# Two query groups' tokens transposed inside pass two, V behind the keys, the tail's FFN in the scores' banks

**Profiler page.** The page is one execution under the profiler, slowest core; times in us unless marked ns, Lnnn a source line. Parts: engine busy times, 40 slices in busy tenths (PEclk is TensorE's granted clock), DMA queues, the critical chain, the costliest instruction groups (busy, mean ns, idle before and its releaser), DMA issues.

```text
span 3203.7 us, 43190 instructions; the slowest of 8 cores (3191.7 to 3203.7 us)
## 1 busy us (share of the span) xinstructions
PE 3091.6 (97%) x14378; PEld 1389.3 (43%) x14378; DVE 1550.5 (48%) x2248; ACT 1066.8 (33%) x1656; POOL 1219.2 (38%) x969
## 2 busy tenths in 40 slices
PE   7799999999999599999999999999999999999997
PEld 2244444444444244444444444444444444444443
DVE  5446787777774144444433333333333355554553
ACT  4344888888885111111111111111111111111111
POOL 3534888888884100011111111111111254444443
PEclk9899999999999799999999999999999999999999
DMA  9953777666656745456656666556665665666654
GB/s 286 311 205 75 151 161 160 145 142 139 141 123 108 172 100 128 119 137 156 151 136 154 149 163 165 135 148 149 163 164 150 150 149 141 142 141 142 138 137 101
DMA packets 673228, 482.60 MB, mean 151 GB/s; under 512 B 584794, under 2 KB 585050, under 8 KB 673008
## 3 DMA queue, kind: packets, MB, share of 16 engines
q1 hardware_dynamic: 605168, 246.18, 37.6%
q0 software_dynamic: 67840, 233.65, 24.2%
HBM read 234.66 MB, written 109.05 MB: 107 GB/s over the span
## 4 chain that ended last, share of the span: by engine, by line
PE 92%; DMA 2%; SPq 2%; DVE 1%; ACT 1%; issue 1%; POOL 0%; DVEq 0%; ACTq 0%; POOLq 0%
PE PS L608 28%; PE PV L623 28%; PE EP L311 7%; PE PY L512 7%; PE PZ L311 7%; PE PF L311 7%; PE EP L591 3%; DMA xr<-x 2%; PE G L350 2%; SPq L1419 1%; PE rot L350 1%; PE PZ L498 1%; PE PY L516 1%; PE rot L378 1%; PE Mq L591 1%
## 5 line engine op out<-in xcount | busy, mean ns | idle before, releaser
L608 PE MATMUL PS<-KT,qT 128*128 128x512 bf16 x4096 | 908.9, 380 | 9.0 <-ACT P L1152 9.0
L623 PE MATMUL PV<-V,PT 128*128 128x512 bf16 x4096 | 904.9, 379 | 0.0
L608 PEld LDWEIGHTS PS<-KT,qT 128*128 128x128 bf16 x4096 | 401.8, 98 | 495.6 <-issue 15.5
L623 PEld LDWEIGHTS PV<-V,PT 128*128 128x128 bf16 x4096 | 400.5, 98 | 483.5
L896 DVE TENSOR_REDUCE mxs<-PS 128x1 f32<-128x1024 f32 x256 | 313.6, 1225 | 536.3 <-PE PS L608 536.3
L1303 POOL DMA_DIRECT2D sc_z<-zs x96 | 51.7, 539 | 951.3 <-PE PS L608 870.6
L1152 ACT ACTIVATE P<-PS,nb 128x2048 bf16<-128x2048 f32 x128 | 250.0, 1953 | 455.7 <-DVE nb L908 455.6
L1147 ACT ACTIVATE al<-nb,nb 128x1 f32<-128x1 f32 x96 | 28.3, 295 | 885.4 <-DVE nb L911 885.4
L512 PE MATMUL PY<-WrT,xnT 128*128 128x512 bf16 x1024 | 233.8, 382 | 0.0
L311 PE MATMUL PZ<-W_dd,xnT 128*128 128x512 bf16 x1024 | 231.5, 379 | 1.3 <-DVE Cs L818 1.3
L311 PE MATMUL PF<-W_eff,xn2T 128*128 128x512 bf16 x1024 | 231.5, 379 | 0.0
(11 more groups left out here) (169 smaller groups left out, 3450.9 us busy)
## 6 DMA issues: line engine op xcount, KB each, us to landing
xr<-x SPq DMA_DIRECT2D x128, 512.0 KB, 5.0
sc_z<-zs POOLq DMA_DIRECT2D x96, 512.0 KB, 4.5
zl<-sc_z POOLq DMA_DIRECT2D x96, 512.0 KB, 5.8
qT<-sc_qT POOLq DMA_DIRECT2D x128, 256.0 KB, 4.8
sc_x<-x SPq DMA_DIRECT2D x64, 256.0 KB, 3.0
sc_xn<-xn3b SPq DMA_DIRECT2D x128, 128.0 KB, 3.4
V<-sc_xn POOLq DMA_DIRECT2D x64, 256.0 KB, 7.2
x2l<-sc_x POOLq DMA_DIRECT2D x32, 512.0 KB, 6.1
```

The source lines that it names most:

```text
L608: ins = t.matmul(PS[:, b * 512:(b + 1) * 512], qT[m % 3][:, c, :], KT[r % 2][:, 4 * b:4 * b + 4, c, :], start=(c == 0), stop=(c == 7))
L623: ins = t.matmul(PV[:, h * 512:(h + 1) * 512], PT[n % 2][:, j, :], V[r % 2][:, j, h * 512:(h + 1) * 512], start=(j == 0), stop=(j == 15))
```

**Old kernel.**

| what | us |
|---|---|
| median of three runs | 3208.3 |
| lowest run | 3202.04 |
| the profiled execution's own time | 3205.26 |
| its span (slowest core) | 3203.7 |
| TensorE busy | 3091.6 (97%) |
| ScalarE busy | 1066.8 (33%) |
| VectorE busy | 1550.5 (48%) |
| GpSimd busy | 1219.2 (38%) |

**Task.**

```python
x = x + attn_a(layernorm(x))   # proj = x @ W_proj.T -> delta, Bs, Cs, residual
                               # delta = softplus(delta @ W_delta.T + b_delta)
                               # dA = exp(delta*A)*B ; dB = cumsum(delta*B, axis=1)
                               # y = dA*sum(x*Cs) + dB*sum(Cs) + residual*D
x = x + ffn(layernorm(x))      # h @ W.T + b + h @ (up_aux @ lora_up @ lora_down @ down_aux).T
x = x + attn_b(layernorm(x))   # softmax(q @ k.T / 32) @ v, over 8192 tokens, width 1024
x = x + ffn(layernorm(x))      # same weights
```

**Patch.** The tokens of query groups 0 and 1 are transposed in iterations NT-7 to NT-4 of pass two, two tiles in each; `qo0` and `xqT` change places in SBUF for it. The keys of chunk 0 are spread 5, 6, 5 over the last three iterations. GpSimd loads V's chunk 0 only after these keys have landed. The first three score tiles read their queries from `qo[0]` in SBUF. Group 1's eight blocks are made in `EP` in iterations -2 and -1, with the bias added on VectorE. The last five FFN products (q >= 27) go to the first two banks of `PS`.

```diff
-    xqT = [qa.new(f"xqT{p}", [128, 8, 512], BF16) for p in range(2)]
-    qo = [qa.new(f"qo{p}", [128, 4, 8, 128], BF16) for p in range(2)]
+    qo0 = qa.new("qo0", [128, 4, 8, 128], BF16)
+    xqT = [qa.new(f"xqT{p}", [128, 8, 512], BF16) for p in range(2)]
+    qo = [qo0, qa.new("qo1", [128, 4, 8, 128], BF16)]
...
+    def ffn_out(q):
+        return EP[:, :] if q < NQ - 5 else PS[:, 0:1024]
...
-        for v in range(16):
+        for v in range(8):
...
         def scores(m):
-            landed(t, qT_ld, m)
+            if m < 3:
+                t.wait_ge(q_cp, 8)
+                lhs = qo[0][:, m, :, :]
+            else:
+                landed(t, qT_ld, m - 3)
+                lhs = qT[m % 3]
...
         def project(q):
-                t.wait_ge(ot_v, q - 1)
+                t.wait_ge(ot_v, min(q - 1, NQ - 5))
...
         def ffn(q):
             landed(t, xn4T_ld, q)
-            t.wait_ge(x3_v, min(q + 2, NQ))
+            if q < NQ - 5:
+                t.wait_ge(x3_v, q + 2)
+            else:
+                t.wait_ge(ex_s, NS)
             if q > 0:
                 t.wait_ge(ot_v, q)
-            product(t, EP, lambda k: xn4T[q % 2][:, k, :], halves(W_eff), f2_mm)
+            product(t, ffn_out(q), lambda k: xn4T[q % 2][:, k, :], halves(W_eff), f2_mm)
...
-            if 0 <= n < 12:
+            if n < 12:
                 for v in range(16 + 4 * n, 20 + 4 * n):
...
     def gpsimd_queries(g):
-        for j in range(16):
-            load_v(g, 0, j)
         g.wait_ge(c_done, 1)
         g.wait_ge(c2_done, 1)
         load_xo(g, 0)
         load_xo(g, 1)
+        g.wait_ge(KT_ld[0], 256)
+        for j in range(16):
+            load_v(g, 0, j)
         store_q(g, 0)
-        load_qT(g, 0)
-        load_qT(g, 1)
-        load_qT(g, 2)
-        store_q(g, 1)
+        load_qT(g, 3)
...
-            if 0 <= n < 12 and n % 2 == 1:
+            if -1 <= n < 12 and n % 2 == 1:
                 store_q(g, 2 + n // 2)
...
     def sync_pass2(y):
+            if n in (NT - 7, NT - 5):
+                j = (n - NT + 7) // 2
+                y.wait_ge(u1_v, NT - 4 + 2 * j)
+                for p in range(2):
+                    y.wait_ge(xn3_st[p], 32 * 4 * (j + 1))
+            if NT - 7 <= n < NT - 3:
+                for i in range(2):
+                    flip_query(y, (n - NT + 7) // 2, 2 * ((n - NT + 7) % 2) + i)
...
-                flip_queries(y, 0)
-            for j in {NT - 2: range(0, 4), NT - 1: range(4, 10), NT: range(10, 16)}.get(n, ()):
+            for j in {NT - 2: range(0, 5), NT - 1: range(5, 11), NT: range(11, 16)}.get(n, ()):
                 flip_keys(y, 0, j)
-            if n == NT:
-                flip_queries(y, 1)
...
     def sync_queries(y):
-        y.wait_ge(y_mm, NT)
         flip_queries(y, 2)
-        flip_queries(y, 3)
...
-            if n in (2, 4, 6, 8):
+            if n in (0, 2, 4, 6, 8):
                 flip_queries(y, n // 2 + 3)
```

More of the change, by code:

```diff
@@ L607, in scores @@
                 for c in range(8):
-                    ins = t.matmul(PS[:, b * 512:(b + 1) * 512], qT[m % 3][:, c, :],
+                    ins = t.matmul(PS[:, b * 512:(b + 1) * 512], lhs[:, c, :],
                                    KT[r % 2][:, 4 * b:4 * b + 4, c, :], start=(c == 0), stop=(c == 7))
@@ L617, in values @@
             if n == 0:
-                t.wait_ge(q_cp, 16)
+                t.wait_ge(q_cp, 8)
             else:
@@ L647, in tensor_attention @@
                 scores(n + 2)
-            if 0 <= n < 12:
+            if n < 12:
                 for v in range(16 + 4 * n, 20 + 4 * n):
-                    if v < 18:
-                        t.wait_ge(q_cp, 16)
+                    if v < 10:
+                        t.wait_ge(q_cp, 8)
                     else:
@@ L888, in queries_out @@
             v.wait_ge(q_mm, u + 1)
-            if e == 0:
+            if e == 0 and j >= 2:
                 landed(v, q_st, j - 2)
@@ L970, in out_add @@
                 landed(v, o_st, q - 2)
-            v.tensor_add(ot[q % 2][:, :], EP[:, :], x3f[q % 2][:, :]).then_inc(ot_v, 1)
+            v.tensor_add(ot[q % 2][:, :], ffn_out(q), x3f[q % 2][:, :]).then_inc(ot_v, 1)
         key_bias(0)
@@ L1134, in scalar_queries @@
         s.wait_ge(ccol_v, 2)
[L1135 to L1140, removed]
+        for e in range(8):
+            s.wait_ge(q_mm, e + 1)
+            s.activation(qo[0][:, :, e, :], Mq[e % 4][:, :], AF.Identity, bias=c_col[:, e:e + 1],
+                         scale=1.0).then_inc(q_cp, 1)
     def scalar_attention(s):
@@ L1264, in load_qT @@
     def load_qT(g, m):
-        if m >= 3:
+        if m >= 6:
             g.wait_ge(s_mm, 4 * (m - 2))
-        if m < NQ and m % 4 == 0:
+        if m < NQ and (m == 3 or m % 4 == 0):
             landed(g, q_st, m // 4)
@@ L1303, in gpsimd_attention @@
                 g.dma_start(out=sc_z[(n - 1) % NQ, :, :], in_=zs[(n - 1) % 2][:, :]).then_inc(z_st[(n - 1) % 2], 16)
-            if 0 <= n and n + 3 < NS:
+            if 1 <= n and n + 3 < NS:
                 load_qT(g, n + 3)
-            if 0 <= n < 12 and n % 2 == 1:
+            if -1 <= n < 12 and n % 2 == 1:
                 store_q(g, 2 + n // 2)
@@ L1420, in flip_keys, with flip_query @@
                               in_=sc_xn3[16 * CHUNK[c] + j, :, :]).then_inc(KT_ld[c % 2], 16)
+    def flip_query(y, j, i):
+        y.dma_start_transpose(out=xqT[j % 2][:, :, i * 128:(i + 1) * 128],
+                              in_=sc_xn3[4 * j + i, :, :]).then_inc(xqT_ld[j % 2], 16)
     def flip_queries(y, j):
-        if j >= 2:
-            y.wait_ge(q_mm, 8 * (j - 1))
+        y.wait_ge(q_mm, 8 * (j - 1))
         for i in range(4):
-            y.dma_start_transpose(out=xqT[j % 2][:, :, i * 128:(i + 1) * 128],
-                                  in_=sc_xn3[4 * j + i, :, :]).then_inc(xqT_ld[j % 2], 16)
+            flip_query(y, j, i)
     def sync_queries(y):
-        y.wait_ge(y_mm, NT)
         flip_queries(y, 2)
-        flip_queries(y, 3)
     def sync_attention(y):
```

**Outcome.** Change in run time: -1.4%.

| what | before | after |
|---|---|---|
| median of all runs, us | 3208.2 | 3162.55 |
| lowest run, us | 3202.04 | 3157.16 |
| the profiled execution's own time, us | 3205.26 | 3162.04 |
| its span (slowest core), us | 3203.7 | 3160.5 |
| TensorE busy, us | 3091.6 (97%) | 3085.0 (98%) |

The ratio after to before is 0.9858, 95% interval 0.9838 to 0.9877: about 45 us, or 1.4%, faster. Some executions of most kernels here, the one before included, are disturbed and up to 20% longer; ratios, and the medians given for experiments, are without them.

A forecast was written before the change was run, and what follows sets the result against it. TensorE, busy 97% of the span, was the bound, so only its idle stretches could be won: handover 44.4 less about 2, so 42, plus tail 7.4, together about 50 us off 3205.3, giving 3155 us, range 3144 to 3178.

The forecast's parts named there:

- The wait at the handover: Between pass two and the scores: TensorE's 29.92 us idle for the second group's transposed tokens goes, counted as 29.9 us.
- The two waits of 4.49 us, and the lower clock: First scores: query blocks fill both waits for the exponential, 9.0 us; lower clock in three groups behind idle time, 5.5 us.
- The transposes added to pass two: Inside pass two: the added transposes use a queue with room and should cost nothing.
- The step that failed: After the handover: V, query store and fourth query tile have some 40 us until needed, taken to be enough.
- the new waiting: At the handover: about 2 us of waiting that the change adds, taken off the 44.4 us gain.
- The tail: Last iterations: FFN waits of 1.79 us on x3 go; 2 x 1.8 + 3.8 = 7.4 us gained.
- The chain from there to the start of the last product: Before the last FFN: from the last projection's end to the transposed tokens takes 9.1 us and stays.
- The slow side: V's sixteen loads hardly overlap, 10.3 us each; first values wait until about 1214, kernel 3277 us; chance of slower 0.02.

**Why the prediction was right, and where it was off.**

The prediction was 3155 us with a range of 3144 to 3178; the median was 3162.55. The mechanism was the one that it named. Of the 45 us, the handover from pass two to attention gave 34.0 in the timelines, and the tail, the last 79 us behind the last scores, gave 8.9. At the handover TensorE had stood still for 29.92 us: the last transposes of keys and, behind them in SyncE's one queue, the transposes of the second query group ran beside GpSimd's 4 MB of V. Undoing the orders of transfers one by one and together brought these waits back.

- **The wait at the handover.** It was expected to fall from 29.9 to about 2 us; it fell to 1.36. The prediction put this down to V's traffic on the keys. The runs say that the place of V is only half of it: with V alone put back ahead of the keys the kernel took 6 us more (13 more than a version without the late tile named below), with the query groups' transposes alone put back to the handover 12 us more (18), with both 21 to 25 us more than that version. Each part without the other leaves TensorE waiting, once for the keys (5.5 to 15.3 us over the cores), once for the second group's tokens (8.5 to 15.9 us). Five keys without V went out in 9.15 us; six with V had taken 26.65. This is what the Trainium skill says in "DMA: Bandwidth & Descriptors", section "Issuing engines are not separate DMA queues": transfers started on SyncE and on GpSimd run on the same 16 DMA engines and interleave. The traces agree: four query transposes took 6.88 us ahead of V in the kernel before, and 25.50 us beside V and the query store after the change.
- **The two waits of 4.49 us, and the lower clock.** They were priced at 9.0 and, with the block behind the long wait, 5.5 us. With the second group's blocks put back ahead of the scores the waits returned on every core, and on the slowest the two score blocks behind them took 9.42 and 9.30 us, not 7.07: 13.6 us. In the traces of the two kernels the three blocks behind idle time ran 6.3 us shorter after the change, where 5.5 was expected. In the kernel before, the mean granted clock of the score block behind such a wait was 0.80, so part of it ran at the lower level of 1.2 GHz; in the changed kernel the same stretch ran at 1.00, all at 2.4 GHz.
- **The transposes added to pass two.** They were expected to cost nothing. Each pair took 2.5 to 2.6 us of the queue, and no cost is seen: the first query group began at 1034.08 us on the slowest core, before at 1034.33. But its start differs by 5 to 11 us between the cores of one execution, with and without these transposes, and a cost below that would not show.
- **The step that failed: that it was enough to look at V, the query store and the fourth query tile, which have some 40 us until they are needed.** TensorE waited for none of these three. But a fourth transfer stood in that order, the third tile of tokens for the key bias. It was loaded only after the query store had landed, 22.8 us after the store's issue on the slowest core, and it was there at 1090.49 us. The key bias on VectorE waited for it, the query blocks stood behind the key bias, and TensorE waited 8.52 us; the block after it took 5.11 us instead of 3.62, at a mean granted clock of 0.70. So the new waiting, for which 2 us had been allowed, was 1.36 + 10.0 us on the core that sets the time, and 1.36 on the other seven. In this execution the kernel lost less than these 10.0 us, since the next slowest core was only 6.1 us faster. With that one tile loaded ahead of V the wait was gone from every core, and the kernel took 3155.7 us. From the first query group to the first values seven cores took 56.8 us, 37 to 47 us less than before, where 42 were forecast; the core with the wait took 66.9. Only this execution has a trace; whether the late tile set the time of the others is not known.
- **The tail.** It was priced at 7.4 us; it gave 8.9 in the trace, and 8.7 to 8.8 when it was put back alone. That is partly luck. Up to the end of the last projection 7.7 us went, about the whole price. The chain from there to the start of the last product was to stay at 9.1 us and grew to 11.0: the product before the last now waits 4.07 us for its tokens and runs in 5.30 us, and the last one then waits 1.62 us for the sum of that product, which stands in the same two banks. In return the last product runs in 3.61 us, where behind a wait of 3.68 us it had run in 6.49, and from its start to the end of the span it is 3.0 us less. Both had been left out of the estimate.
- **The slow side.** V's sixteen loads were feared to hardly overlap, which would have made them 165 us long. They were issued in 8.48 us and took 2.8 to 20.7 us each to land, so that all were there by 1073.6 us at the latest, 28.6 us after the first was issued, and the first values waited for V on no core.

The sum in the trace: 28.6 (the wait) + 9.0 + 6.3 (lower clock: 16.27 - 13.97, 8.75 - 7.07 and 9.39 - 7.07) - 10.0 = 33.9 at the handover, where the two timelines show 34.0, and 8.9 in the tail. That the version without the late tile comes within 1 us of the forecast time is partly luck too: the forecast was taken off one execution of 3205.3 us, and the median before was 3208.2.

**What to carry to other kernels.**

A long wait for one transfer is often the end of a line: ask which queue it stands in, what is ahead of it there, and which traffic of other queues shares the engines, and move each of them; here either move without the other left the kernel 13 to 18 us slower. When transfers are put in a new order, list everything that is issued behind a wait for landing, small loads too, and who consumes them in order; a load of 256 KB held the slowest core up by 10 us, and the kernel by about 6, because it came after such a wait. Where eight cores run and the slowest counts, a margin must hold for the core with the latest landing and not for the median.

**What the runs showed of the hardware that was not expected.**

The same store of 1 MB, issued behind the same V loads, took between 10.8 and 22.8 us to land on the eight cores of one execution.

An idle stretch of 1.36 us left the block behind it at 7.07 us on every core; one of 4.49 us made it 8.36 to 9.97 us over all cores of the two versions that have it. A wait of one length was not always followed by one clock: in the version with the tail put back, the last product ran behind 3.5 to 3.7 us of idle time on every core, in 3.61 us on three of them (mean granted clock 1.00) and in 5.30 to 6.37 us on the other five (0.68 to 0.56).
